# Retiming the side steps of an attention kernel around its groups of value products

**Profiler page.** One profiled execution on the slowest core, in us unless ns is written; L12 is line 12 of the kernel. 1 busy time (PEld: TensorE's weight loads), 2 busy tenths in 40 slices (PEclk: granted clock), 3 DMA queues, 4 the chain that ended last, 5 costly groups with the idle time before them and its releaser, 6 DMA issues.

```text
span 3506.2 us, 57799 instructions
## 1 busy us (share of the span) xinstructions
PE 3304.7 (94%) x14568; PEld 2001.7 (57%) x14568; DVE 2601.6 (74%) x3760; ACT 1752.8 (50%) x3025; POOL 2394.0 (68%) x1732
## 2 busy tenths in 40 slices
PE   6999999999999989999999999999999999999964
PEld 5555555556555565555655555555655556555532
DVE  7888577767888578885888858887688866888642
ACT  4455455555455554555555455555555555455531
POOL 2788657774777847777577765778567784777832
PEclk9999999999999999999999999999999999999986
DMA  4000211004122242222322233222332223222288
GB/s 141 12 14 10 68 56 24 21 11 126 55 82 81 66 144 82 78 77 75 115 80 78 78 102 95 75 78 84 114 94 82 81 72 108 62 80 81 67 262 266
DMA packets 251553, 295.91 MB, mean 84 GB/s; under 512 B 116368, under 2 KB 116880, under 8 KB 251280
## 3 DMA queue, kind: packets, MB, share of 16 engines
q1 hardware_dynamic: 251280, 292.84, 28.1%
HBM read 185.71 MB, written 84.00 MB: 77 GB/s over the span
## 4 chain that ended last, share of the span: by engine, by line
PE 78%; DVE 8%; issue 6%; ACT 3%; POOL 2%; DMA 2%; DVEq 0%; ACTq 0%; SPq 0%; POOLq 0%
PE sum_bank L1150 25%; PE score_bank L1010 13%; PE max_bank L942 12%; PE score_bank L1015 12%; DVE x_low L694 3%; PE side_bank L1071 3%; DVE tile_max L751 2%; PE score_bank L972 2%; PE side_bank L1086 1%; PE side_bank L1088 1%; POOL pool_total L501 1%; PE side_bank L972 1%; DMA x_in<-in_x 1%; DVE keys_low L788 1%; PE side_bank L1034 1%
## 5 line engine op out<-in xcount | busy, mean ns | idle before, releaser
L501 POOL TENSOR_TENSOR pool_total<-pool_total,probs 128x512 f32<-128x512 f32 x1408 | 1906.8, 1354 | 342.9 <-ACT probs L616 222.4
L751 DVE TENSOR_REDUCE tile_max<-max_bank 128x1 f32<-128x512 f32 (+1 forms) x1920 | 1296.1, 688 | 422.1 <-PE max_bank L942 397.0
L616 ACT ACTIVATE probs<-score_bank 128x512 f32<-128x512 f32 x2048 | 1151.0, 597 | 752.6 <-PE score_bank L1015 700.3
L1150 PE MATMUL sum_bank<-probs,values 128*64 128x512 f32 x4096 | 935.4, 598 | 0.0
L1010 PE MATMUL score_bank<-queries,keys_high 128*128 (+1 forms) x2048 | 835.7, 409 | 17.3 <-ACT probs L616 14.8
L1015 PE MATMUL score_bank<-queries_shift,keys_low 128*128 128x512 f32 x2048 | 804.5, 394 | 2.8 <-ACT queries_shift L602 2.8
L942 PE MATMUL max_bank<-keys_high,search_q 128*128 128x512 f32 x1792 | 776.6, 433 | 20.4 <-DVE tile_max L751 14.9
L1150 PEld LDWEIGHTS sum_bank<-probs,values 128*64 128x64 f32 x4096 | 271.5, 136 | 531.6 <-issue 467.2
L942 PEld LDWEIGHTS max_bank<-keys_high,search_q 128*128 128x128 f32 x1792 | 336.1, 188 | 281.9 <-issue 140.3
L1010 PEld LDWEIGHTS score_bank<-queries,keys_high 128*128 128x128 f32 x2048 | 384.9, 188 | 179.1 <-ACT probs L616 67.3
L807 DVE TENSOR_TENSOR dve_total<-dve_total,probs 128x512 f32<-128x512 f32 x384 | 431.1, 1123 | 61.5 <-ACT probs L616 53.0
(11 more groups left out here) (164 smaller groups left out, 3070.7 us busy)
## 6 DMA issues: line engine op xcount, KB each, us to landing
x_in<-in_x SPq DMA_DIRECT2D x64, 1024.0 KB, 5.3
resid<-in_x SPq DMA_DIRECT2D x56, 1024.0 KB, 5.3
out<-resid SPq DMA_DIRECT2D x56, 1024.0 KB, 4.2
lat_in<-lat_scratch SPq DMA_DIRECT2D x120, 128.0 KB, 3.1
search_q<-queries SPq DMA_DIRECT2D x56, 256.0 KB, 4.5
mix_in<-lat_scratch SPq DMA_DIRECT2D x112, 128.0 KB, 3.1
mix_in<-clat_scratch SPq DMA_DIRECT2D x112, 128.0 KB, 3.2
queries_shift<-queries SPq DMA_DIRECT2D x64, 128.0 KB, 4.3
```

The costliest lines, as they stand in the source:

```text
L501: nc.gpsimd.tensor_tensor(pool_total[:, :], pool_total[:, :], probs[:, t % NE, :], ALU.add)\
L616: nc.scalar.activation(probs[:, t % NE, :], score_bank[t % NS][:, :], ACT.Exp).then_inc(probs_ready, 1)
L751: nc.vector.reduce_max(out, searched[:, :], AX.X).then_inc(max_taken, 1)
L1150: mm(sum_bank[half, :], values[:, u, :], probs[:, u % NE, :], start=u < 2, stop=u >= KEYTILES - 2).then_inc(probs_used, 1)
```

**Old kernel.**

| what | value |
|---|---|
| time, median of 3 runs | 3510.61 us (3505.67 to 4622.93) |
| the profiled execution's own time | 3508.32 us, span 3506.2 us |
| TensorE matmul busy | 3304.7 us, 94% |
| VectorE busy | 2601.6 us, 74% |
| GpSimd busy | 2394.0 us, 68% |
| ScalarE busy | 1752.8 us, 50% |
| chain that ended last, by engine | TensorE 78%, VectorE 8%, issue 6%, ScalarE 3% |
| granted TensorE clock, mean | 0.984 |
| granted clock, 800 to 3200 us | 1.00 |

**Computes.**

```python
def conv1x1(x, w):
    return einsum('bchw,oc->bohw', x, w / sqrt(w.shape[1]))

def casual_attention(q, k, v):
    score = softmax(einsum('bcn,bcm->bnm', q, k), axis=-1)
    return einsum('bnm,bcm->bnc', score, v)

th, ph, g = (conv1x1(x, w).reshape(B, 64, 4096) for w in (w_theta, w_phi, w_g))
lat = casual_attention(th, ph, g).reshape(B, 64, 64, 64)
sa_out = gamma_sa * conv1x1(lat, w_o) + x
enc = conv1x1(sa_out, w_theta).reshape(B, 64, 4096)
lat2 = casual_attention(enc, concepts.T, concepts.T).reshape(B, 64, 64, 64)
out = gamma_moca * conv1x1(lat2, w_o) + sa_out
```

**Patch.** The side steps of TensorE at a tile (the turn, the concept steps, the output steps) are issued ahead of that tile's group of value products instead of behind it, and the tables give most concept and output steps another tile. A tile of the TensorE table can now hold several concept steps: both pairs of concept scores stand at tile 15, ahead of its group. ScalarE's two concept exponentials move from tile 22 to 19 and its copy of the mixed latents from 16 to 10. The waits and the arithmetic stay as they are.

```diff
--- before.py
+++ after.py
@@ -1140,6 +1140,21 @@
                     if not last:
                         for ahead, i in plan[t][1:]:
                             planned(ahead, i)
+                    if t in PE_TURN and not first:
+                        if side >= 2 and PE_TURN[t] == 0:
+                            pe.wait_ge(resid_added, KTILES * (kb - 2 * BLOCKS) + FIRST)
+                        turn(b, j - 1)
+                    for step in PE_CONCEPT.get(t, ()) if side >= 1 else ():
+                        if step == "enc":
+                            pe.wait_ge(clat_ready, kb - BLOCKS + FIRST)
+                            pe.wait_ge(lat_ready, kb + FIRST)
+                            if side >= 2:
+                                pe.wait_ge(resid_added, KTILES * (kb - 2 * BLOCKS) + FIRST)
+                        concept_step(step, b - 1, j)
+                    if side >= 2 and t in PE_OUTPUT:
+                        if PE_OUTPUT[t] == 1:
+                            pe.wait_ge(clat_ready, kb - BLOCKS + 1 + FIRST)
+                        output_step(PE_OUTPUT[t], kb - 2 * BLOCKS)
                     if t % AV == AV - 1:
                         if t == AV - 1:
                             pe.wait_ge(sums_folded, kb + FIRST)
@@ -1149,21 +1164,6 @@
                             half = slice(64 * (u % 2), 64 * (u % 2) + 64)
                             mm(sum_bank[half, :], values[:, u, :], probs[:, u % NE, :], start=u < 2,
                                stop=u >= KEYTILES - 2).then_inc(probs_used, 1)
-                    if t in PE_TURN and not first:
-                        if side >= 2 and PE_TURN[t] == 0:
-                            pe.wait_ge(resid_added, KTILES * (kb - 2 * BLOCKS) + FIRST)
-                        turn(b, j - 1)
-                    if side >= 1 and t in PE_CONCEPT:
-                        if PE_CONCEPT[t] == "enc":
-                            pe.wait_ge(clat_ready, kb - BLOCKS + FIRST)
-                            pe.wait_ge(lat_ready, kb + FIRST)
-                            if side >= 2:
-                                pe.wait_ge(resid_added, KTILES * (kb - 2 * BLOCKS) + FIRST)
-                        concept_step(PE_CONCEPT[t], b - 1, j)
-                    if side >= 2 and t in PE_OUTPUT:
-                        if PE_OUTPUT[t] == 1:
-                            pe.wait_ge(clat_ready, kb - BLOCKS + 1 + FIRST)
-                        output_step(PE_OUTPUT[t], kb - 2 * BLOCKS)
 
             def finish(b):
                 if not isinstance(b, int) or b > 1:
@@ -1208,15 +1208,15 @@
 ACT_SUMS = LEAD
 DVE_FOLD, DVE_TURN = 4, 7
 PE_TURN = {6: 0}
-PE_CONCEPT = {8: "enc", 12: "max", 15: "shift", 18: "scores 0", 19: "scores 1", 21: "sums 0", 22: "sums 1",
-              25: "turn"}
-ACT_CONCEPT = {2: "lat", 11: "enc", 18: "shift", 22: "probs", 25: "sums"}
-DVE_CONCEPT = {10: "enc", 13: "max", 25: "normalize"}
+PE_CONCEPT = {8: ("enc",), 11: ("max",), 13: ("shift",), 15: ("scores 0", "scores 1"), 17: ("sums 0",), 18: ("sums 1",),
+              21: ("turn",)}
+ACT_CONCEPT = {2: "lat", 11: "enc", 16: "shift", 19: "probs", 22: "sums"}
+DVE_CONCEPT = {10: "enc", 12: "max", 22: "normalize"}
 POOL_CONCEPT = 4
-PE_OUTPUT = {26: 0, 27: 1, 29: 2, 30: 3}
-POOL_OUTPUT = {"mix": 12, "low": 18}
-ACT_OUTPUT = 16
-DVE_OUTPUT = {27: 0, 29: 1, 30: 2, 31: 3}
+PE_OUTPUT = {23: 0, 25: 1, 27: 2, 29: 3}
+POOL_OUTPUT = {"mix": 3, "low": 14}
+ACT_OUTPUT = 10
+DVE_OUTPUT = {24: 0, 26: 1, 28: 2, 30: 3}
 
 
 # ---- launch: one core; inputs and outputs as the reference has them ----
```

**Outcome.** New time over old: 1.0168, so slower.

| | before | after |
|---|---|---|
| time, median | 3509.12 us (4 runs) | 3567.28 us (4 runs, 3566.02 to 3568.01) |
| ratio after to before, 95% interval | | 1.0168 [1.0151, 1.0186] |
| profiled span | 3506.2 us | 3563.9 us |
| TensorE busy | 3304.7 us | 3327.7 us |
| mean granted clock | 0.984 | 0.983 |

One run of before, at 4622.93 us, stands far outside the others and is left out of the ratio, though the median of the four counts it. The mean granted clock is 0.984 and 0.983, and between 800 and 3200 us it is 1.00 in both kernels, so the 57.7 us between the two spans are not a matter of the clock.

What follows compares the result with a forecast made beforehand. The prediction took TensorE, busy 94% of the span, to bound the kernel. It summed 3510.6 + 56 (shift) + 11 (output additions) - 7 (first blocks) = 3571 us and predicted 3570 us, with a range of 3512 to 3600.

Steps and rivals of the forecast that it cites:

- TensorE bounds the attention blocks and little can be won there: Attention blocks: any new TensorE wait adds to the end; only existing waits, 14.8 us for late exponentials, can be won back.
- The shift must wait 1.0 us for VectorE: At the concept's shift, tile 13: TensorE arrives after 1.86 us, VectorE's maxima are ready after 2.86, so TensorE waits 1.0 us.
- 56 blocks at 1.0 us, +56 us: The shift's wait of 1.0 us was charged in all 56 blocks where the concept runs: +56 us.
- The output additions beside searches, +11 us: Tiles 24 to 30: VectorE needs 8.2 us, TensorE 6.9; an estimated 0.3 us of wait in 36 blocks, +11 us.
- In the first block of an image VectorE is behind already: First block of a batch: part of the shift's and output additions' waits is paid there now, -7 us.

**Why the prediction was right, and where its terms were off.**

The forecast was 3570 us (3512 to 3600), and the time is 3567.28 us, against 3509.12 before. The mechanism and the size of its main term were right; that the sum came within 4 us of the time is in part luck, since its other terms erred to both sides, as told below. The main cause of the slowdown is that TensorE now waits in every block with a concept step for VectorE's two row maxima of the concept attention, because the maxima products, and the shift (the products that lay the negated maxima out as a row for the concept's scores), were moved into the run of searches before a value group. With only TensorE's maxima products moved from tile 12 to 11, its shift from 15 to 13 and VectorE's maxima from 13 to 12, the kernel took 3560.99 us against 3506.6, and its attention stages lost 52.7 us of TensorE's time, where the whole change lost 51.0.

- TensorE bounds the attention blocks and little can be won there: right. Scores waited 14.8 us in all for exponentials before, and 12.7 us after. Moving the two concept exponentials and ScalarE's copy under the value products removed no wait that counted.
- The shift must wait 1.0 us for VectorE, which has one search maximum and the pair to do first: right in mechanism and size. In the 42 blocks between the first and the last of an image it starts 0.98 to 1.01 us late.
- 56 blocks at 1.0 us, +56 us: the count was too high. In the seven last blocks, which have no searches beside them, the shift is only 0.38 us late. In the seven first blocks it is 0.74 to 0.77 us late, but there it stands in place of waits that searches had for their banks before (14.9 us in all before, 1.9 after), and the block did not grow (39.79 us before, 39.43 after, in the fourth image).
- A term was missing: the maxima products, one tile earlier, themselves wait 0.21 us for VectorE's subtraction and lose 0.10 us at the restart, 0.31 x 42 = 13 us, about as much as the count was too high (14 - 7 x 0.38 = 11 us).
- The output additions beside searches, +11 us: wrong. VectorE was charged the recorded duration, 0.68 or 0.69 us, for each of eight search maxima and four additions, 8.2 us in all against 6.9 of TensorE's. In the trace after, neighbours start 0.60 to 0.64 us apart (the search maximum at 2305.44, the addition at 2306.04), so the eight search maxima and four additions run from 2305.44 to 2312.84, 7.4 us in all, and TensorE waits for none of the additions. The last blocks even gained: the stretch to their last group went from 8.35 to 7.04 us, while the turn and output step that left it account for only 0.8 (11.56 to 10.77 us for the same stretch of a middle block). Before, the last output step there, in the fourth image, started 0.58 us behind the product before it (1643.46 to 1644.04), as it waited for VectorE's addition; after, 0.24 us (1667.02 to 1667.26).
- The Trainium skill, in "Perfetto Trace Analysis", section "DVE / Act Engine Instruction (TENSOR_ADD, Activation, etc)", says that the profiler's window runs from the start in the ALUs to the acknowledgement of the write, while the next instruction may begin its prefetch once execution is done. The trace agrees in kind: 0.68 to 0.69 us recorded, 0.60 us from start to start.
- In the first block of an image VectorE is behind already, so part of both waits is paid there now, -7 us: right in direction, but the first blocks shrank by only 7 x 0.40 = 2.8 us.
- The projections were not in the sum: they grew by 10.1 us, of which the early maxima and shift alone bring 1.6. By chance this is nearly the 11 us that the output additions were to cost and did not.

Two rivals fell. That the shift merely stood too near the maxima: with the shift moved from tile 13 to 15 the kernel took 3562.55 us, since the search of tile 15 then waited 0.90 us for its bank instead. That VectorE's queue order alone was at fault: with the concept's pair ahead of the search maximum of tile 12 it took 3542.01 us, the shift no longer waited, and the next search did. What VectorE lacks is time between two value groups. Before, the concept's pair of maxima (2250.24 to 2251.52) stood behind the last search maximum that a search ahead of the group needs. The two search maxima queued behind the pair were worked off under the group, while TensorE ran the values of eight tiles for 3.6 us and asked for nothing of VectorE's. TensorE, then VectorE, in the kernel before:

```profile
2250.58 0.40 PE L942 MATMUL max_bank<-keys_high,search_q 128*128 128x512 f32 x1
...
2251.04 0.39 PE L1015 MATMUL score_bank<-queries_shift,keys_low 128*128 128x512 f32 x1
2251.36 3.65 PE L1150 MATMUL sum_bank<-probs,values 128*64 128x512 f32 x16
...
2251.44 1.28 DVE L751 TENSOR_REDUCE tile_max<-max_bank 128x1 f32<-128x512 f32 x2
```

With maxima and shift put back on either side of the group and the rest of the change kept, the kernel took 3528.72 us, and the middle block 44.81 us against 45.94. How much of this needs the shift behind the group, and how much only the maxima one tile later, was not tried. By the rows before, a shift ahead of the group could have started at 2251.04 + 0.23 = 2251.27, and the pair ended at 2251.52, so an estimate is 0.25 us of wait instead of 1.00.

That last run had been expected at 3495 to 3508 us. About 10 us of the miss are its own placement (0.22 us in a middle block, mostly the concept's scores waiting for ScalarE's copy of the shift), and about 11 us lie in the projections and belong to the rest of the change. There TensorE's last turn waits for VectorE, which stands at the branch from the attention code to the projection code and waits for nothing that the profile shows: 8.7 us in four places before, 16.3 in the changed kernel. Why this grew is not settled.

**What to carry to other kernels.**

A long group of products that needs nothing from a helper engine is where that engine catches up, so put a chain such as product, reduction, next product across such a group, or at least so late before it that what queues behind the reduction falls under the group. Before moving a step, count the helper's queue up to the step's result, with start-to-start distances and not with recorded durations. When a consumer moves later and the time does not change, look for the next thing in the same queue: in a queue of fixed order the debt is paid by whoever asks next, here a search waiting for its bank.

**What the runs showed of the hardware.**

- Restart after a wait: a product of 512 columns behind a wait starts 0.33 us before the next one, where it is 0.23 otherwise (the search at 2268.61 and the score at 2268.94, in the run with VectorE's maxima at 11; the concept's scores at 2224.72 and 2225.05 in the run with the shift behind the group). Waits ahead of such products cost TensorE 0.10 us more than their length.
- The first fp32r product behind fp32 products: behind a value group it takes 0.34 us to the next (2293.10 to 2293.44 in the changed kernel, 0.23 otherwise), and behind a product with the concept's values (65 columns) 0.63 us, as here in the changed kernel:

```profile
2294.59 1.02 PE L1071 MATMUL side_bank<-cprobs,cvalues 128*65 128x512 f32 x2
2295.05 0.79 PE L942 MATMUL max_bank<-keys_high,search_q 128*128 128x512 f32 x1
2295.68 0.39 PE L1010 MATMUL score_bank<-queries,keys_high 128*128 x1
```

- The idle time in the list of waits understates a wait of TensorE: it shows 0.85 us where the start is 1.00 us late, since the modelled end of a matmul lies 0.39 us behind its start and the next could start after 0.23.
